# Attention and expert layer on one core: a smaller first routing part, routing moved ahead of attention, late tiles turned in pairs

## The chip, the core and the metric

The kernel runs on one core of a Trainium2 chip. The metric is the device time of one execution in microseconds (us). The five engines that matter are TensorE (PE; its weight loads are PEld), VectorE (DVE), ScalarE (ACT), GpSimd (POOL) and SyncE (SP, which here only issues transfers). Each runs its own program in order, and they wait for one another through semaphores.

## What is computed

The input is x of 8 sequences by 512 tokens by 256 features, in float32. The reference, cut to what matters:

```python
x = x + attention(layernorm(x))     # 16 heads of 16; only the first 16 positions of a sequence attend
x = x + experts(layernorm(x))

def attention(x):                   # three iterations of softmax on 16 x 16 keys per head,
    ...                             # stopped early where the mean change is small; the other rows get the bias ob
def experts(x):
    scores = sigmoid(tokens @ router.T)              # 32 experts in 4 groups of 8
    sfc = scores + bias
    groups = top 2 of the 4 groups by the sum of their two best sfc
    chosen = top 4 experts of those groups
    w = 2.5 * scores[chosen] / sum(scores[chosen])
    y = sum over chosen e of w[e] * down[e](silu(gate[e] x) * up[e] x)
    return y + shared_down(silu(shared_gate x) * shared_up x)
```

## The kernel before

**Tiles.** The 4096 tokens are 32 tiles of 128. Tile 0 holds the 128 rows that attend (16 positions of 8 sequences), and all of attention is done on it. Tiles 1 to 31 need only the bias of attention's output, so their routing and their shared expert can start while attention runs. A program's token number n stands for tile n + 1, and n = 31 is tile 0.

**Before the loop.** For each token tile: DVE adds the bias and takes the statistics (`add_bias`, `moments`, then a reciprocal root, either on POOL by `inverse_root` or on DVE by `newton`); ACT normalises the tile (T in the tables below, `normalise`, L809); PE transposes it (T on PE, `turn`, L965); ACT copies it out of PSUM (L, `keep_turned`, L814); PE multiplies it with the router (L on PE, `logits_of_tile`, L971). When the logits of a part are there, ACT takes the sigmoid (C, `scores`, L818) and DVE chooses groups and experts in six pieces (R, the generator `chosen`, L1318 to L1375), PE counts places with triangular matmuls (X, `rank`, L992 to L1004), and DVE turns the counts into slots (the generator `slots_of`, two more R, L1385 to L1392). Parts are `PARTS`: before, tiles 1 to 8, 9 to 16 and 17 to 31, and tile 0 at the end.

**Staging and moving.** ACT writes four copies of a normalised tile, each row with the number of its pair (S, `stage`, L841 and L843), and POOL scatters the four copies to the slots in DRAM with four indirect DMAs (`move`, L756). There are four staging places, of which a tile n uses place n modulo 4 up to `NARROW`, and from there on only places 2 and 3, because the other two become the first places of the loop's input. A `stage` waits until the earlier move from its place has landed; a `move` waits for its stage and for the slots of its part (`slots_ready`). Tiles that are staged only in the loop stand in `STAGE_IN_LOOP` by the unit at whose start ACT stages them.

**The shared expert** runs for two tiles at a time, in units of gate (G), up (U) and down (D); PE L1016 and L1067, ACT L876 and L880, DVE L1599; DVE adds the result to x (A, L1582).

**Attention** is a chain of 23 steps on PE (`after_dve` waits for DVE or ACT, then a few matmuls): transposes L1090, projections L1100, per-head maps L1107, keys and values L1114 and L1116, then three iterations (L1123, L1133, L1139, exponential on ACT L885 by item E, L1146, copy on ACT L900, L1151, L1158). Three tables written out by hand, `FILL_PE`, `FILL_ACT` and `FILL_DVE`, say which other items each engine does before it waits in each step. On DVE the items of step k stand before it takes what PE gave in step k + 1.

**The loop.** 137 units of 128 slots: SP loads a unit's rows (L599), PE transposes them (L1179), ACT copies (L908), PE does gate and up (L1192), ACT the silu (L913), DVE the product (L1802), PE down (L1205), ACT copies (L923), POOL scatters the result to DRAM (L766). Loads of unit 24 and later wait for the last moves from staging places 2 and 3, and units from 32 on for the move of tile 0 (`moved_last`, n = 31). POOL does 4 scatters before move 29, 5 more before move 30 and 5 more before move 31 (`SOON`). ACT's program in the loop is in order too, so that a stage that waits for a move holds up its unit's silu.

The rule for places and the wait of a move, which the prediction follows:

```python
def move_of(n):
    return n % MOVES if n < NARROW else MOVES // 2 + n % (MOVES // 2)
...
STAGE_IN_LOOP = {0: 25, 2: 26, 5: 27, 8: 28, 11: 29, 15: 30, 18: 31}
...
pool.wait_ge(slots_ready, 1 + [a <= t < b for a, b in PARTS].index(True))
pool.wait_ge(staged, 2 * n + 2)
```

## Time and profile before

| | |
|---|---|
| runs | 442.29, 444.08 and 439.11 us, median 442.29 |
| profiled execution: span, first to last instruction | 441.1 us |
| PE busy | 363.4 us, 82% of the span |
| DVE busy | 303.3 us, 69% |
| POOL busy | 301.9 us, 68% |
| ACT busy | 238.5 us, 54% |
| loop on PE | from 179.7 us (first L1179) to 411 us (last L1205) |

Of the profiled execution the page shows the span and nothing around it; the median of the runs is 1.2 us longer than that span. Times in rows are us from the start of the span. In a timeline row the numbers are the start and the length, then engine, line, operation, tile written and tiles read, and in brackets how long the engine stood idle just before and who released it. Busy shares are averages over two very different halves: the stretch before the loop, where PE, ACT, DVE and POOL hand small pieces to one another, and the loop, where PE works nearly without a gap.

### The profile page before, as it was taken

How to read it: one execution, taken by the hardware profiler on the slowest of the kernel's cores; microseconds unless marked ns; L12 is line 12 of the kernel's file. 1: busy time of each engine (PE TensorE's matmuls, PEld its weight loads, DVE VectorE, ACT ScalarE, POOL GpSimd, SP SyncE). 2: the span in 40 equal slices, each digit the busy share in tenths (PEclk: the TensorE clock that was granted, in tenths of full speed). 3: DMA queues.
4: the chain of work that ended last, by engine and by line, in shares of the span. 5: the costliest groups of instructions: out<-in, count | busy, mean ns of one | idle time of the engine just before them, and what ended most of it. 6: DMA issues, size and time to landing. Idle time of an engine off the chain costs nothing.

```text
span 441.1 us, 9457 instructions
## 1 busy us (share of the span) xinstructions
PE 363.4 (82%) x2368; PEld 295.4 (67%) x2368; DVE 303.3 (69%) x1097; ACT 238.5 (54%) x612; POOL 301.9 (68%) x438
## 2 busy tenths in 40 slices
PE   0468899999788898799959999999999999999200
PEld 0354666757346455588849899999989989998200
DVE  3669995963997965367524468885477847887847
ACT  1454693578564656557725566556555656655100
POOL 5511888677887887877878777777777776666300
PEclk9999996999999999999989999999999999999855
DMA  7990233432228968778965885652798898997796
GB/s 168 250 332 24 90 115 115 155 119 92 111 103 330 397 243 273 266 234 274 291 200 170 274 241 152 186 173 97 255 308 282 293 328 278 340 292 250 264 309 214
DMA packets 47033, 98.01 MB, mean 222 GB/s; under 512 B 8697, under 2 KB 30846, under 8 KB 45696
## 3 DMA queue, kind: packets, MB, share of 16 engines
q1 hardware_dynamic: 33968, 62.70, 45.9%
q0 software_dynamic: 12720, 34.62, 21.1%
q8 instruction: 23, 0.38, 0.4%
q14 instruction: 34, 0.28, 0.2%
q10 hardware_dynamic: 288, 0.03, 0.1%
HBM read 53.93 MB, written 44.57 MB: 223 GB/s over the span
## 4 chain that ended last, share of the span: by engine, by line
PE 63%; DVE 15%; DMA 9%; issue 4%; ACT 3%; POOL 3%; SPq 1%; POOLq 0%; DVEq 0%; ACTq 0%
PE two_banks L1192 24%; PE two_banks L1205 12%; PE two_banks L1016 7%; PE two_banks L1179 6%; PE two_banks L1067 5%; DMA loopb<-slots_dram 3%; PE two_banks L971 3%; DVE x_sb L1816 3%; DMA slots_dram<-loopb,slot_i 2%; PE two_banks L965 2%; DMA gu_w<-pairs_dram 1%; DMA pairs_dram<-routing,loopb 1%; POOL pairs_dram L766 1%; PE two_banks L1151 1%; DVE loopb L1599 1%
## 5 line engine op out<-in xcount | busy, mean ns | idle before, releaser
L756 POOL DMA_INDIRECT slots_dram<-loopb,slot_i x128 | 129.0, 1008 | 49.3 <-issue 25.4
L1192 PE MATMUL two_banks<-routing,staged_w 128*128 128x128 f32 x1096 | 145.8, 276 | 0.1
L1192 PEld LDWEIGHTS two_banks<-routing,staged_w 128*128 128x128 f32 x1096 | 134.1, 193 | 0.4 <-ACT routing L908 0.4
L1205 PE MATMUL two_banks<-dn_w,routing 128*128 x274 | 83.3, 386 | 1.5 <-DVE routing L1802 1.3
L1802 DVE TENSOR_TENSOR routing<-routing,two_banks 128x128 f32<-128x128 f32 x137 | 39.1, 286 | 65.6 <-ACT routing L913 59.2
L1842 DVE COPY staged_w<-gu_w 128x512 f32 x137 | 62.2, 455 | 15.7 <-issue 12.4
L913 ACT ACTIVATE routing<-two_banks 128x128 f32<-128x128 f32 x137 | 38.0, 277 | 57.6 <-PE two_banks L1192 57.5
L1016 PE MATMUL two_banks<-gu_w,sgu_w 128*128 128x512 f32 (+1 forms) x128 | 63.1, 624 | 3.1 <-DVE loopb L1599 2.3
L1179 PE MATMUL two_banks<-ident,loopb 128*128 128x128 f32 x274 | 52.9, 275 | 10.3 <-DMA loopb<-slots_dram 8.9
L908 ACT ACTIVATE routing<-two_banks 128x256 f32<-128x256 f32 x137 | 52.0, 380 | 13.3 <-PE two_banks L1179 13.3
L766 POOL DMA_INDIRECT pairs_dram<-routing,loopb x44 | 45.7, 1038 | 17.4 <-issue 15.3
L1179 PEld LDWEIGHTS two_banks<-ident,loopb 128*128 128x128 f32 x274 | 38.0, 142 | 26.0 <-DMA loopb<-slots_dram 10.7
L1205 PEld LDWEIGHTS two_banks<-dn_w,routing 128*128 128x128 f32 x274 | 41.8, 193 | 3.4 <-issue 3.0
L766 POOL DMA_INDIRECT pairs_dram<-routing,stats x33 | 35.0, 1059 | 9.7 <-issue 7.3
L841 ACT ACTIVATE loopb<-x_sb,shift,rstd 128x1024 f32<-128x1024 f32 x32 | 39.5, 1234 | 2.8 <-DMA slots_dram<-loopb,slot_i 2.7
L1016 PEld LDWEIGHTS two_banks<-gu_w,sgu_w 128*128 128x128 f32 x128 | 24.0, 203 | 25.2 <-issue 18.4
L923 ACT ACTIVATE routing<-two_banks 128x256 f32<-128x256 f32 x77 | 29.6, 384 | 13.9 <-PE two_banks L1205 13.9
L965 PE MATMUL two_banks<-ident,gu_w 128*128 128x128 f32 x62 | 14.8, 337 | 22.2 <-POOL gu_w L736 15.9
L1067 PE MATMUL two_banks<-sdn_w,loopb 128*128 128x256 f32 x124 | 30.2, 386 | 3.2 <-ACT gu_w L880 1.3
L965 PEld LDWEIGHTS two_banks<-ident,gu_w 128*128 128x128 f32 x62 | 9.8, 183 | 28.5 <-POOL gu_w L736 15.8
L1067 PEld LDWEIGHTS two_banks<-sdn_w,loopb 128*128 128x128 f32 x124 | 22.6, 190 | 8.5 <-issue 3.5
L766 POOL DMA_INDIRECT pairs_dram<-sgu_w,loopb x20 | 20.0, 999 | 8.2 <-issue 7.5
(302 smaller groups left out, 514.6 us busy)
## 6 DMA issues: line engine op xcount, KB each, us to landing
loopb<-slots_dram SPq DMA_DIRECT2D x137, 128.5 KB, 2.8
routing<-pairs_dram SPq DMA_DIRECT2D x14, 512.0 KB, 5.3
loopb<-pairs_dram SPq DMA_DIRECT2D x10, 512.0 KB, 4.4
slots_dram<-blank SPq DMA_DIRECT2D x33, 136.0 KB, 27.1
gu_w<-in_gate_up SPq DMA_DIRECT2D x2, 2048.0 KB, 10.7
gu_w<-pairs_dram SPq DMA_DIRECT2D x8, 512.0 KB, 7.8
gu_w<-in_gate_up SPq DMA_DIRECT2D x6, 512.0 KB
x_sb<-in_x SPq DMA_DIRECT2D x2, 1024.0 KB, 13.9
```

What stands on the lines that cost most here:

```text
L756: pool.indirect_dma_start(out=slots_dram, out_offset=bass.IndirectOffsetOnAxis(ap=slot_i[:, at:at + 1], axis=0), in_=xg[:, r, :] if n < TT ...
L766: pool.indirect_dma_start(out=pairs_dram, out_offset=bass.IndirectOffsetOnAxis(ap=(kept_ids[:, u:u + 1] if u < KEPT else xg[:, place_of(u) ...
L841: act.activation(rows_of[:, :, 0:D], x_sb[:, t, :].unsqueeze(1).to_broadcast([P, TOPK, D]), ACT.Identity, bias=shift[:, t:t + 1], scale=rs ...
L908: act.activation(xT[:, u % 2], turn_ps[u % 2], ACT.Copy).then_inc(xT_ready, 1)
L913: act.activation(silu[:, u % 2, 0:I], bank[2 + u % 2][:, 0:I], ACT.Silu).then_inc(silu_done, 1)
L1016: ins = pe.matmul(o[:, 0:n], weights[:, m, c, :], xnT[:, 4 * q:4 * q + n // P, c, :], start=(c == 0), stop=(c == KC - 1))
L1067: ins = pe.matmul(pair_y_ps[:, i, :], pair_hid[:, m, t:t + P], sdn_w[:, m, :], start=(m == 0), stop=(m == 1))
L1179: ins = pe.transpose(turn_ps[u % 2][:, c, :], xg[:, place_of(u), c * P:(c + 1) * P], ident[:, :])
L1192: ins = pe.matmul(bank[2 + u % 2][:, m * P:(m + 1) * P], staged_w[:, u % 2, c, m * I:(m + 1) * I], xT[:, u % 2, c, :], start=(c == 0), sto ...
L1205: ins = pe.matmul(y_ps(u), hid[:, u % 2, 0:P], w, start=True, stop=True)
L1802: dve.tensor_tensor(hid[:, u % 2, 0:I], silu[:, u % 2, 0:I], bank[2 + u % 2][:, I:2 * I], ALU.mult).then_inc(hid_ready, 1)
L1842: dve.tensor_copy(staged_w[:, u % 2].rearrange("p c i -> p (c i)"), gu_w[:, bass.ds(ids[first][u % EIDS], 1)].rearrange("p a c i -> p (a c ...
```

## The change

It alters the lists of parts and the three tables, and a few lines that depend on them. There are now five parts (tiles 1 to 4, 5 to 8, 9 to 16, 17 to 31, and tile 0), so `R0` and `R1` cover four tiles each, `R2` eight, `R3` fifteen, and `R4` tile 0. On PE all of the first three parts' transposes, logits and ranks, and nine gate and up units, stand before attention's first matmul; on DVE, statistics and routing of these parts stand before the copy that attention's first step waits for. The late tiles (n from 16 on) are transposed in pairs, into two PSUM banks in turn. Tiles 25, 26 and 27 are staged before the loop, and 28 to 30 at its units 0, 3 and 6. `NARROW` is 26. The second group's root is asked before attention's rows are multiplied, the third group's root is taken on DVE, and POOL makes the constants of routing first. SP issues the shared down weights ahead of attention's weights and of the last token group.

```diff
-PARTS = [(1, 9), (9, 17), (17, 32)]
+PARTS = [(1, 5), (5, 9), (9, 17), (17, 32)]
-N_CONSTS = 34
+N_CONSTS = 36
+N_FIRST_CONSTS = 25
-NARROW = 24
+NARROW = 26
-STAGE_IN_LOOP = {0: 25, 2: 26, 5: 27, 8: 28, 11: 29, 15: 30, 18: 31}
+STAGE_IN_LOOP = {0: 28, 3: 29, 6: 30, 9: 31}
-ROOTS = [1, 1, *GROUPS_OF_TILES[0:3]]
+ROOTS = [1, 1, *GROUPS_OF_TILES[0:2]]
 FILL_DVE = [
-    "R0 R0 N6 R0 R0 R0 R0 P0 P1 P2 R0 R0 N0 U0 N1 N2 U1",
...
+    "R0 R0 R0 R0 R0 R0 P0 R0 R0 N1 N2 R1 R1 R1 U0 R1 R1 R1 P1 P2 R1 R1 U1 N3 R2 R2 R2 U2 R2 R2 R2 N4 U3 R2 R2 N5",
...
-        logit_ps = [bank[4], bank[5]]
+        logit_ps = [bank[4], bank[6], bank[5]]
...
                     sp.dma_start(sgu_w[:, :, :, :], sh_gate_up).then_inc(shared_w_in, 16)
+                    sp.dma_start(sdn_w[:, :, :], sh_down).then_inc(shared_w_in, 16)
                     sp.dma_start(w4[:, :, :, :], qkvo).then_inc(w4_in, 16)
-            sp.dma_start(sdn_w[:, :, :], sh_down).then_inc(shared_w_in, 16)
...
             def turn(n):
-                turned[0] = n + 1
                 pe.wait_ge(xn_ready, n + 1)
+                if n == LATE_TURNS + 1:
+                    pe.wait_ge(slots_ready, 3)
+                elif n >= 2:
+                    pe.wait_ge(xnT_ready, [m for m in turned if turn_banks[m] == turn_banks[n]][-1] + 1)
                 if n >= LATE_TURNS:
-                    pe.wait_ge(xnT_ready, n)
                     wait_if(pe, logits_kept, (n - LATE_TURNS) // LATE_LOGITS)
-                elif n >= 2:
-                    pe.wait_ge(xnT_ready, n - 1)
+                turned.append(n)
...
-            pe.wait_ge(scores_done, 2)
+            pe.wait_ge(scores_done, 3)
...
             statistics(0)
             centre_row(at_d, at_c)
+            add_bias(1)
             shifts(*GROUPS_OF_TILES[0])
-            statistics(1)
+            moments(1)
+            ask_root(*GROUPS_OF_TILES[1])
...
             shifts(*GROUPS_OF_TILES[1])
-            statistics(2)
+            add_bias(2)
             dve.wait_ge(attw_in, 32)
-            dve.wait_ge(consts_made, N_CONSTS)
+            dve.wait_ge(consts_made, N_FIRST_CONSTS)
```

Three places show how instructions stand now.

On ACT, around the first exponential of attention (L885 before, L889 now), before the change; L841 with L843 is a stage, here that of n = 11:

```order
L826 ACT_TABLE_LOAD
L826 ACTIVATE table_out<-half 128x1
L885 ACTIVATE routing<-routing 128x512
L826 ACT_TABLE_LOAD
L826 ACTIVATE table_out<-half 128x1
L900 ACTIVATE routing<-two_banks 128x512
L814 ACTIVATE gu_w<-two_banks 128x256
L880 ACTIVATE gu_w<-two_banks 128x512
L841 ACTIVATE loopb<-x_sb,shift,rstd 128x4x256
L843 ACTIVATE loopb<-pair_ids 128x4
```

And the same place now, where L845 with L847 is a stage, here of n = 15:

```order
L880 ACTIVATE loopb<-two_banks 128x512
L884 ACTIVATE gu_w<-two_banks 128x512
L830 ACT_TABLE_LOAD
L830 ACTIVATE table_out<-half 128x1
L889 ACTIVATE routing<-routing 128x512
L830 ACT_TABLE_LOAD
L830 ACTIVATE table_out<-half 128x1
L904 ACTIVATE routing<-two_banks 128x512
L884 ACTIVATE gu_w<-two_banks 128x512
L845 ACTIVATE loopb<-x_sb,shift,rstd 128x4x256
L847 ACTIVATE loopb<-pair_ids 128x4
```

Before, the stages of n = 0 to 10 stand ahead of the first exponential, now those of n = 0 to 14, and n = 15 is the first behind it.

On DVE, after attention's keys and values (dn_w and routing from PSUM, L1699 and L1703), before the change:

```order
L1699 TENSOR_TENSOR dn_w<-two_banks,head_mask 128x1024 x2
L1703 TENSOR_TENSOR routing<-two_banks,quad_mask 128x4x64 x4
L1599 TENSOR_TENSOR loopb<-loopb,two_banks 128x512
L1390 MAX top<-routing 128x8 x8
L1392 TENSOR_SCALAR slot_i<-top 128x32
L1731 TENSOR_TENSOR routing<-two_banks,row_sb 128x256
L1732 TENSOR_TENSOR routing<-routing,row_sb 128x256
```

And the same place now:

```order
L1706 TENSOR_TENSOR dn_w<-two_banks,head_mask 128x1024 x2
L1710 TENSOR_TENSOR routing<-two_banks,quad_mask 128x4x64 x4
L1323 TENSOR_TENSOR routing<-routing,row_sb 128x480
L1328 TENSOR_TENSOR gu_w<-routing 128x240
L1329 TENSOR_TENSOR gu_w<-routing 128x240
L1335 TENSOR_TENSOR gu_w<-gu_w 128x120
```

Before, the second part's slots and the first iteration (L1731) follow the values; now the fifteen tiles of the fourth part (L1323 on 480 scores) follow them at once, and the first iteration stands behind that part's choice.

On PE, where attention's first transposes stand (L1090 before, L1095 now), before the change:

```order
L992 MATMUL two_banks<-gu_w,ones_b 128x256
L994 MATMUL two_banks<-gu_w,lower 128x256
L965 MATMUL two_banks<-ident,gu_w 128x128 x4
L1016 MATMUL two_banks<-gu_w,sgu_w 128x512 x2
L971 MATMUL two_banks<-rt_w,gu_w 128x32 x4
L1090 MATMUL two_banks<-ident,routing 128x128 x4
```

And now:

```order
L997 MATMUL two_banks<-gu_w,ones_b 128x256
L999 MATMUL two_banks<-gu_w,lower 128x256
L1002 MATMUL two_banks<-gu_w,ones_b 128x32
L1004 MATMUL two_banks<-gu_w,ones_b 128x32
L1021 MATMUL two_banks<-gu_w,sgu_w 128x512 x2
L1095 MATMUL two_banks<-ident,routing 128x128 x4
```

Before, attention began behind the first part's rank (L992 and L994); now it begins behind the rank of the third part, which also takes the totals (L1002 and L1004).

## Rows read from the trace of the kernel before

**Rows 1.** What PE waited for from 178 us on: total, times, longest
```profile
PE two_banks L1179 <- DMA loopb<-slots_dram: 8.9, 4, 5.5
```

**Rows 2.** Chain that ended last, from 214 us: start, length, what
```profile
223.37 2.43 DMA slots_dram<-loopb,slot_i
226.28 2.28 DMA loopb<-slots_dram
...
229.29 1.71 PE two_banks L1192 x8
...
238.69 2.43 DMA slots_dram<-loopb,slot_i
...
244.20 0.89 PE two_banks L1192 x8
245.75 0.89 PE two_banks L1192 x8
```

**Rows 3.** Timeline of POOL: start, length, what
```profile
41.95 2.99 POOL L756 DMA_INDIRECT slots_dram<-loopb,slot_i  x1 [14.73 <-DVE slot_i L1392]
...
133.81 1.15 POOL L756 DMA_INDIRECT slots_dram<-loopb,slot_i  x1 [1.76 <-DVE slot_i L1392]
...
176.51 0.96 POOL L756 DMA_INDIRECT slots_dram<-loopb,slot_i  x1 [1.38 <-issue]
...
180.53 0.96 POOL L756 DMA_INDIRECT slots_dram<-loopb,slot_i  x1 [0.19 <-issue]
```

**Rows 4.** Timeline of ACT
```profile
15.12 0.60 ACT L809 ACTIVATE gu_w<-x_sb,shift,rstd 128x256 f32<-128x256 f32 x1 [11.92 <-DVE shift L1274]
...
99.58 0.63 ACT L885 ACTIVATE routing<-routing 128x512 f32<-128x512 f32 x1
...
102.77 0.60 ACT L900 ACTIVATE routing<-two_banks 128x512 f32<-128x512 f32 x1 [1.04 <-PE two_banks L1146]
...
111.50 0.60 ACT L818 ACTIVATE routing<-routing 128x480 f32<-128x480 f32 x1
...
185.05 1.24 ACT L841 ACTIVATE loopb<-x_sb,shift,rstd 128x1024 f32<-128x1024 f32 x1 [0.86 <-DMA slots_dram<-loopb,slot_i]
```

**Rows 5.** Timeline of PE at the loop's start: gate and up of unit 4
```profile
187.76 1.06 PE L1192 MATMUL two_banks<-routing,staged_w 128*128 128x128 f32 x8
```

**Rows 6.** Timeline of DVE up to 62 us
```profile
28.34 0.42 DVE L1318 TENSOR_TENSOR routing<-routing,row_sb 128x256 f32<-128x256 f32 x1 [2.70 <-ACT routing L818]
...
37.04 0.16 DVE L1565 TENSOR_REDUCE staged_w<-local_sb 128x2 f32<-128x32 f32 x1
...
39.47 0.41 DVE L1385 TENSOR_TENSOR routing<-two_banks,first_slot 128x256 f32<-128x256 f32 x1
...
41.55 2.28 DVE L1281 TENSOR_TENSOR x_sb<-x_sb,row_sb 128x2048 f32<-128x2048 f32 x1
...
44.47 2.70 DVE L1288 BATCH_NORM_STATS2 stats<-x_sb 128x6 f32<-128x256 f32 x8
...
50.55 0.17 DVE L1555 SCALAR_TENSOR_TENSOR shift<-mv,rstd 128x8 f32<-128x8 f32 x1
```

**Rows 7.** Timeline of DVE from 62 us
```profile
75.53 0.41 DVE L1695 TENSOR_TENSOR routing<-two_banks,row_sb 128x256 f32<-128x256 f32 x1
...
80.47 0.42 DVE L1693 TENSOR_TENSOR routing<-routing,row_sb 128x256 f32<-128x256 f32 x1
...
83.66 2.36 DVE L1699 TENSOR_TENSOR dn_w<-two_banks,head_mask 128x1024 f32<-128x1024 f32 x2
...
112.78 0.66 DVE L1318 TENSOR_TENSOR routing<-routing,row_sb 128x480 f32<-128x480 f32 x1
...
125.86 0.66 DVE L1599 TENSOR_TENSOR loopb<-loopb,two_banks 128x512 f32<-128x512 f32 x1
...
129.09 0.65 DVE L1385 TENSOR_TENSOR routing<-two_banks,first_slot 128x480 f32<-128x480 f32 x1
```

**Rows 8.** The page, costliest groups: the shared expert's down matmuls
```profile
L1067 PE MATMUL two_banks<-sdn_w,loopb 128*128 128x256 f32 x124 | 30.2, 386 | 3.2 <-ACT gu_w L880 1.3
```

141 lines of the change are left out of this document (82 added, 59 removed), and 64 rows, old and new, of tables (FILL_ACT, FILL_PE).

## The prediction

> **What bounds the kernel now.** I read the waits of PE in the loop first, then the chain that ended last, then POOL's timeline, then ACT's and DVE's. PE works almost without a gap in the loop; from 178 us on its only large wait is for input rows, 8.9 us in four places, the longest 5.5 [rows 1]. The chain shows whose fault that is. Unit 24's load is issued at 226.28, when the first DMA of move 30 has landed (223.37 + 2.43), and unit 32's follows the last DMA of move 31, which starts at 238.69 [rows 2]. So up to unit 31, whose gate and up start at 244.20, the loop is paced by POOL's moves; behind it every unit takes 1.55 us (245.75 - 244.20) and nothing but small waits is left. The kernel's time is therefore the start of unit 31 plus 441.1 - 244.2 = 196.9 us, and I ask only what the change does to that start.
>
> POOL's moves begin at 41.95, when the first slots are known, and the seventeenth (n = 16) at 133.81, again released by slots, 1.76 us after POOL fell idle [rows 3]. From there nine moves end at 180.53 + 0.96 = 181.49, so 47.7 us, or 5.2 each and one pause of 1.2 (the 1.38 at 176.51) where a move narrows to two places. They have landed when ACT's stage at unit 2 starts, 185.05, so 3.6 us later [rows 3, 4]. Gate and up two units on, of unit 4, start at 187.76, 2.7 us behind that stage [rows 5].
>
> **The change part by part.** *An earlier first part.* First normalised tile: 15.12 [rows 4]; with routing's constants alone ahead of the root I put it 1.4 us earlier (an estimate, between 0 and 3). Eight tiles took 28.34 - 15.12 = 13.2 us to their scores [rows 4, 6], 1.65 each, so four take 6.6: scores at 20.3. DVE has by then a group's bias to add (2.28, the row at 41.55 [rows 6]) and is free at 21.0. The six pieces took 37.04 - 28.34 = 8.7 us for eight tiles [rows 6], and for fifteen 125.86 - 112.78 = 13.1 less one shared product of 0.6, so 12.5 [rows 7]; on that line four take 6.5. Slots took 41.55 - 39.47 = 2.1 for eight [rows 6], for fifteen 133.81 - 0.3 - 129.09 = 4.4 less a product, so 3.7 [rows 3, 7]; four take 1.2. With 1.3 of preparation between, POOL starts near 30.5, 11.5 us sooner than at 41.95.
>
> *Routing ahead of attention.* DVE now does in one run, from 21.0, before the copy that attention's first step waits for: choices of 4, 4 and 8 tiles (6.5 + 6.5 + 8.7), their slots (1.2 + 1.2 + 2.1), the preparation (39.47 - 37.04 = 2.4), statistics and roots of two groups (50.55 - 44.47 = 6.1 each), one bias (2.3), four shared products (4 x 0.65) and some six short counts (1.5, an estimate). That is 47.2 us, to 68.2. The third part's scores come from PE and ACT and I allow 1.5 us of waiting for them (0 to 6): 69.7. Only then is the normalisation of tiles 17 to 24 possible.
>
> Behind it stand the copy (0.6), a bias of seven tiles (2.0), six projection copies (1.5; by rows of smaller and larger tiles 1.0 to 2.5), statistics of seven tiles (5.4), a product (0.65), the keys' norm (80.47 + 0.42 - 75.53 = 5.4 [rows 7]), a product and an addition (1.35), keys and values (2.36 [rows 7] and four small ones, 3.6): 20.5 us. In between DVE waits for the projections: PE has two late tiles to turn, which can't start before 69.7, two down products of 8 x 30.2 / 124 = 1.95 each [rows 8] with a copy by ACT between them, and 24 matmuls, and is done near 78, where DVE is ready at 72.3. I charge 5.8. Keys and values are there at 96.0.
>
> What this adds is a wait that the kernel didn't have. The fourth part, tiles 17 to 31, stands on DVE ahead of the first iteration, but its last logits stand on PE behind the first iteration's matmuls: two transposes, a down product, two logits, a transpose, a down product, a logit (3.9 for the two products, 3 for the rest, 1 for hand-overs with ACT). So DVE stands idle for some 10 us, with the whole of attention queued behind it. ACT adds a copy, a table load and the sigmoid (0.60 [rows 4]), 2.3 in all: scores of part four at 106.2. From there to its slots: 12.5 + 0.65, the iteration's query norm (4.3; at most the 5.4 of the keys'), 0.65, 3.7, so 21.8: slots at 128. Before they were there for 133.81.
>
> *More tiles staged early.* Of the stages 15 stand ahead of the first exponential, before 11; but the exponential itself moves from 99.58 [rows 4] to behind the fourth part's slots. Stage 15 stands behind it on ACT: after the slots come 2.1 us of DVE, the exponential and the copy of its transpose (102.77 + 0.60 - 99.58 = 3.8, of which 1.04 was a wait for PE [rows 4], so 2.75), a copy of 0.5, the stage 1.35. It is ready at 134.7. POOL, 11.5 us ahead at its start, has used up stages 0 to 14 by about 120 and waits 15 us. Then it needs 5.2 for move 15: n = 16 starts at 140, 6 us later than before.
>
> *Stages in the loop.* Unit 0 now stages n = 28, which needs move 26 landed; before, unit 2 needed only move 24. Eleven moves: 47.7 + 2 x 5.2 = 58.1, landing 3.6: 201.7. Everything else that the loop's start needs is earlier: attention's end (some 50 us behind slots), PE's shared work, SP's loads, whose first two places wait for moves 24 and 25 now; they land 5 and 10 us before move 26. If that cover went they would cost that much. Gate and up of unit 2 start 2.7 later, 204.4. Before, 27 units from 187.76 to 244.20 took 56.4, less 6.6 of waits and 0.8 for a half-rate restart, so 49.0 [rows 1, 2, 5]; 29 units take 3.1 more and, with two stages fewer in them, some 1.5 less: 50.6. Unit 31 starts at 255.0, against 244.20: +10.8. POOL's own end no longer decides: 14 moves and 9 scatters from 140 bring move 30 to about 230, and unit 24 gets there at 241.
>
> The pairs of late transposes, the order of SP's weight loads and POOL's constants I cost at nothing: they lie beside DVE's run of 47 us, which sets the pace there. Were DVE not the slowest, PE and ACT would be, with the 1.5 and 5.8 us above as what shows of them.
>
> Sum: 441.1 + 10.8 = 451.9 on the span, and 1.2 by which the median of the runs lies above it: 453.
>
> PE stands idle for some 4 us before the late tiles; after 5.5 us of waiting in the loop the same eight matmuls took 1.71 instead of 0.89 [rows 1, 2], and 2 of the 5.8 us are for that. The Trainium skill (TensorE: Matmul & The Clock Gate, section HAM oscillation — how this bites in real kernels) says that gaps in matmul work send the array back to half rate each time; the row at 229.29 agrees. By that rule for every gap the sum would be some 455, and with no loss at all 451. For a move's landing the skill (DMA: Bandwidth & Descriptors, section Anatomy of one DMA) fits 2.0 us and a term for the bytes, by which a move of 139 KB would land in 2.3 us, an estimate; here 3.6 passed, so I keep 3.6, and by the page the sum would be 452.
>
> **The rivals.** *The head start is carried through.* If stages keep up, moves run from 30.5 on without a pause and unit 31 starts 11.5 us earlier: 441.1 - 11.5 + 1.2 = 431. For it speaks that waits for moves are the loop's only large ones [rows 1]; against it that the stage of n = 15 and the fourth part's slots stand where they stand in ACT's and DVE's order. It would need that part's scores by 94, which is less than the DVE work ahead of them alone.
>
> *The waits that I added are hidden.* Without 1.5, 5.8 and 1.5 of the hand-overs, scores of part four come at 97.4, n = 16 at 131.2, unit 31 at 246.2: 444.3, no change that can be told. This is the lower end of my sum, and DVE's rows make it firm.
>
> *Half-rate matmuls and blocked stages.* If the third part's scores come 6 us late and the projections at half rate, part four's scores come at 112 to 113: 460. It belongs to the slower side, as does my forecast.
>
> That the change doesn't do what it says holds in one point: the fourth part isn't routed ahead of attention's work but inside its first iteration.
>
> **How the numbers follow.** A measurement of this kernel tells 1%, 4.4 us, from no change. Slower by more than that, with the forecast and the half-rate case: 0.70. Within 1%, mostly the hidden waits: 0.17. Faster, the head start carried: 0.13. The range leaves out the carried head start and the far end of the half-rate case: 441 to 462.
>
> **What would show it.** Right: the first move near 30.5; DVE idle for about 10 us just before its product of 128x480 with the bias row, released by ACT's sigmoid; POOL idle for 10 to 18 us before the move of n = 15, released by ACT's stage; n = 16 near 140; at unit 0 ACT waiting for moves to land, to about 202; no wait over 2 us for units 24 and 32; unit 31 near 255. Wrong: n = 16 moved before 130, or the loop started before 190, or attention's end and not the moves holding up unit 0.

## The result and the profile after

| | before | after |
|---|---|---|
| median of the runs, us | 442.78 (439.11 to 444.08, 4 runs) | 468.36 (468.00 to 470.12, 4 runs) |
| ratio to before, 95% interval | 1 | 1.0612 (1.0552 to 1.0672) |
| span of the profiled execution, us | 441.1 | 468.4 |
| start of unit 31's gate and up, us | 244.20 | 271.18 |
| from there to the span's end, us | 196.9 | 197.2 |

The changed kernel is slower by 25.6 us; the forecast was +10.8. The last two lines say where to look: behind unit 31 nothing changed, so all of it (271.18 - 244.20 = 27.0 in the profiles) arises ahead of unit 31. What follows goes by that start. Medians are of all runs, while ratios and their intervals compare only executions within 1.5% of the fastest of their kernel.

PE's waits from 204 us on, engine, line and releaser, then us in total, times, longest. They answer to [rows 1]:

```profile
PE two_banks L1184 <- DMA loopb<-slots_dram: 4.1, 2, 3.3
PE two_banks L1210 <- DVE routing L1809: 3.6, 2, 3.2
```

The 8.9 us of waiting for rows have shrunk to 4.1, and these lie at units 0 and 1, not at units 24 and 32: the loop is no longer paced by moves, it starts late. Unit 31 comes 271.18 - 210.79 = 60.4 us behind unit 0. The wait for DVE's L1809 is unit 0's product, held up by the stage of n = 28 in ACT's program. The chain that ended last shows it (it answers to [rows 2]; start, length, what):

```profile
213.43 2.71 DMA slots_dram<-loopb,slot_i
216.35 1.05 issue
217.78 0.30 DVE routing L1809
218.21 1.22 PE two_banks L1210 x2
```

POOL's timeline, which answers to [rows 3]: first move, move of n = 15, of n = 16, of n = 20 and of n = 23.

```profile
30.84 1.23 POOL L760 DMA_INDIRECT slots_dram<-loopb,slot_i  x1 [12.73 <-ACT loopb L847]
...
141.27 0.96 POOL L760 DMA_INDIRECT slots_dram<-loopb,slot_i  x1 [11.11 <-ACT loopb L847]
...
146.57 0.96 POOL L760 DMA_INDIRECT slots_dram<-loopb,slot_i  x1 [0.19 <-issue]
...
170.04 0.96 POOL L760 DMA_INDIRECT slots_dram<-loopb,slot_i  x1 [2.91 <-ACT loopb L847]
...
194.18 0.96 POOL L760 DMA_INDIRECT slots_dram<-loopb,slot_i  x1 [8.98 <-ACT loopb L847]
```

POOL starts 11.1 us sooner than before (41.95) and is 12.8 us behind at n = 16 (133.81 before). Then it stands twice more, each time for a stage.

ACT's timeline, which answers to [rows 4]: the first normalised tile, the fourth part's sigmoid, the first and the last exponential, the stage of n = 23 (the third row from the end), tile 0's normalisation (attention is over) and the stage of n = 28, which waits for a move to land.

```profile
13.85 1.09 ACT L813 ACTIVATE gu_w<-x_sb,shift,rstd 128x256 f32<-128x256 f32 x2 [10.65 <-DVE shift L1279]
...
111.62 0.60 ACT L822 ACTIVATE routing<-routing 128x480 f32<-128x480 f32 x1
...
136.14 0.63 ACT L889 ACTIVATE routing<-routing 128x512 f32<-128x512 f32 x1 [1.13 <-DVE routing L1749]
...
182.52 0.63 ACT L889 ACTIVATE routing<-routing 128x512 f32<-128x512 f32 x1 [0.58 <-DVE routing L1749]
...
192.06 1.23 ACT L845 ACTIVATE loopb<-x_sb,shift,rstd 128x1024 f32<-128x1024 f32 x1
...
198.39 0.60 ACT L808 ACTIVATE staged_w<-x_sb,shift,rstd 128x256 f32<-128x256 f32 x1 [2.17 <-DVE shift L1779]
...
216.25 1.24 ACT L845 ACTIVATE loopb<-x_sb,shift,rstd 128x1024 f32<-128x1024 f32 x1 [5.90 <-DMA slots_dram<-loopb,slot_i]
```

In the trace of before, the row of ACT that answers to the last but one is this, attention's end there:

```profile
163.49 0.60 ACT L804 ACTIVATE staged_w<-x_sb,shift,rstd 128x256 f32<-128x256 f32 x1 [2.05 <-DVE shift L1772]
```

So attention takes 198.39 - 136.14 = 62.3 us from its first exponential, and took 163.49 - 99.58 = 63.9 [rows 4]. It begins 36.6 us later and ends 34.9 later. What that stretch holds shows in the windows (us, then busy time and instructions of PE, PEld, DVE, ACT and POOL, granted clock, DMA share, GB/s), first of before, then of after:

```profile
99.58:163.49 63.91, 56.45 (x320) 34.43 (x319) 48.20 (x201) 38.84 (x64) 51.99 (x93) 1.00 0.57 218
```

```profile
136.14:198.39 62.25, 48.24 (x277) 28.27 (x275) 33.79 (x110) 32.84 (x55) 39.02 (x71) 1.00 0.56 208
```

DVE lost 14.4 us of work from attention (the fourth part's routing, now ahead of it), PE 8.2, and attention is as long as it was. DVE's timeline tells why; it answers to [rows 6, 7]: the last row of attention's keys and values, the fourth part's first row and its slots, two steps of attention, attention's last addition, and tile 0's first row.

```profile
99.62 1.41 DVE L1710 TENSOR_TENSOR routing<-two_banks,quad_mask 128x256 f32<-128x256 f32 x4
...
112.26 0.66 DVE L1323 TENSOR_TENSOR routing<-routing,row_sb 128x480 f32<-128x480 f32 x1 [11.23 <-ACT routing L822]
...
133.85 0.22 DVE L1397 TENSOR_SCALAR slot_i<-top 128x60 int32<-128x60 f32 x1
...
152.27 0.43 DVE L1738 TENSOR_TENSOR routing<-two_banks,row_sb 128x256 f32<-128x256 f32 x1 [7.17 <-PE two_banks L1128]
...
170.54 0.26 DVE L1754 RECIPROCAL staged_w<-two_banks 128x16 f32<-128x16 f32 x1 [9.51 <-PE two_banks L1156]
...
194.73 0.42 DVE L1774 TENSOR_TENSOR x_sb<-two_banks,routing 128x256 f32<-128x256 f32 x1 [0.94 <-PE two_banks L1173]
...
204.74 0.19 DVE L1323 TENSOR_TENSOR routing<-routing,row_sb 128x32 f32<-128x32 f32 x1 [5.28 <-ACT routing L822]
```

In the trace of before, the row that answers to the first of these is this:

```profile
85.93 1.41 DVE L1703 TENSOR_TENSOR routing<-two_banks,quad_mask 128x256 f32<-128x256 f32 x4
```

So the 36.6 us by which attention's first exponential comes later fall into two pieces. Keys and values are done at 101.03, where they were done at 87.34: 13.7 us, gathered behind the routing of the first three parts. From there to the exponential are 35.1 us (101.03 to 136.14), where there were 12.2: 22.9 us more, for DVE's wait of 11.23 and the fourth part's choice, which now stand in between.

DVE stands idle for 7.2 and 9.5 us in the middle of attention, for PE. PE is not idle then, as its timeline shows (its end answers to [rows 5]):

```profile
93.79 3.52 PE L1121 MATMUL two_banks<-routing,dn_w 128*128 128x256 f32 x8
...
143.62 1.99 PE L1072 MATMUL two_banks<-sdn_w,loopb 128*128 128x256 f32 x8 [0.62 <-DVE loopb L1604]
146.39 1.97 PE L1072 MATMUL two_banks<-sdn_w,loopb 128*128 128x256 f32 x8 [0.78 <-ACT gu_w L884]
148.19 3.60 PE L1021 MATMUL two_banks<-gu_w,sgu_w 128*128 128x512 f32 x8
151.63 0.61 PE L1128 MATMUL two_banks<-loopb,routing 128*128 128x128 f32 x4
...
199.04 0.44 PE L970 MATMUL two_banks<-ident,staged_w 128*128 128x128 f32 x2 [4.34 <-ACT staged_w L808]
199.31 3.25 PE L1072 MATMUL two_banks<-sdn_w,loopb 128*128 128x256 f32 x8
202.35 0.89 PE L976 MATMUL two_banks<-rt_w,routing 128*128 128x32 f32 x4
...
210.79 2.05 PE L1197 MATMUL two_banks<-routing,staged_w 128*128 128x128 f32 x8 [0.86 <-ACT routing L912]
```

Between DVE's output of an iteration and the matmul that attention needs next (L1128 at 151.63) stand two shared down products and two shared gate and up products, from 143.62 on. In before such products stood beside DVE's routing; now DVE has nothing beside them. At the end there are 12.4 us from attention's end to unit 0 (198.39 to 210.79): tile 0's transpose, a down product in front of its logits, its choice on DVE. In before unit 0's gate and up stand here:

```profile
180.65 1.16 PE L1192 MATMUL two_banks<-routing,staged_w 128*128 128x128 f32 x8
```

That is 17.2 us behind attention's end (163.49), and unit 31 came 63.6 behind unit 0, where it now comes 60.4. So of the 27.0 us attention's end accounts for 34.9, and the two stretches behind it give back 4.8 and 3.2.

### The profile page after: what moved, and what is told of

It is laid out like the page before. It is cut to its first block, busy times and chain, and to the rows that moved or that the text cites. A ratio compares the mean times of both kernels' runs of the same rounds, so it can differ in the third digit from the quotient of the medians.

```text
span 468.4 us, 9499 instructions
## 1 busy us (share of the span) xinstructions
PE 373.8 (80%) x2370; PEld 302.3 (65%) x2370; DVE 310.7 (66%) x1139; ACT 239.5 (51%) x610; POOL 297.5 (64%) x439
## 4 chain that ended last, share of the span: by engine, by line
PE 45%; DMA 4%; issue 2%; DVE 1%; POOL 1%; SPq 1%; ACT 0%; POOLq 0%; DVEq 0%; ACTq 0%
PE two_banks L1197 25%; PE two_banks L1210 13%; PE two_banks L1184 6%; DMA gu_w<-pairs_dram 2%; DVE x_sb L1823 1%; DMA pairs_dram<-routing,loopb 1%; POOL pairs_dram L770 1%; SPq L627 1%; DMA slots_dram<-loopb,slot_i 1%; PE two_banks L1030 0%; PE two_banks L1080 0%; PE two_banks L1037 0%; POOLq L784 0%; DVEq L286 0%; ACT sdn_w L927 0%
## 5 line engine op out<-in xcount | busy, mean ns | idle before, releaser
L760 POOL DMA_INDIRECT slots_dram<-loopb,slot_i x128 | 127.5, 996 | 79.6 <-ACT loopb L847 57.8
L1197 PE MATMUL two_banks<-routing,staged_w 128*128 128x128 f32 x1096 | 147.9, 279 | 0.9 <-ACT routing L912 0.9
L1197 PEld LDWEIGHTS two_banks<-routing,staged_w 128*128 128x128 f32 x1096 | 136.3, 195 | 1.3 <-ACT routing L912 1.2
L1809 DVE TENSOR_TENSOR routing<-routing,two_banks 128x128 f32<-128x128 f32 x137 | 39.2, 286 | 59.1 <-ACT routing L917 51.1
L1849 DVE COPY staged_w<-gu_w 128x512 f32 x137 | 63.1, 462 | 12.2 <-issue 12.2
L770 POOL DMA_INDIRECT pairs_dram<-routing,loopb x44 | 44.2, 1005 | 21.0 <-issue 20.7
L845 ACT ACTIVATE loopb<-x_sb,shift,rstd 128x1024 f32<-128x1024 f32 x32 | 39.4, 1233 | 7.1 <-DMA slots_dram<-loopb,slot_i 7.1
L1072 PE MATMUL two_banks<-sdn_w,loopb 128*128 128x256 f32 x124 | 33.2, 415 | 3.8 <-ACT gu_w L884 2.3
L1072 PEld LDWEIGHTS two_banks<-sdn_w,loopb 128*128 128x128 f32 x124 | 24.3, 206 | 10.5 <-issue 5.8
```

The source lines that it names most:

```text
L760: pool.indirect_dma_start(out=slots_dram, out_offset=bass.IndirectOffsetOnAxis(ap=slot_i[:, at:at + 1], axis=0), in_=xg[:, r, :] if n < TT ...
L770: pool.indirect_dma_start(out=pairs_dram, out_offset=bass.IndirectOffsetOnAxis(ap=(kept_ids[:, u:u + 1] if u < KEPT else xg[:, place_of(u) ...
L845: act.activation(rows_of[:, :, 0:D], x_sb[:, t, :].unsqueeze(1).to_broadcast([P, TOPK, D]), ACT.Identity, bias=shift[:, t:t + 1], scale=rs ...
L1072: ins = pe.matmul(pair_y_ps[:, i, :], pair_hid[:, m, t:t + P], sdn_w[:, m, :], start=(m == 0), stop=(m == 1))
L1197: ins = pe.matmul(bank[2 + u % 2][:, m * P:(m + 1) * P], staged_w[:, u % 2, c, m * I:(m + 1) * I], xT[:, u % 2, c, :], start=(c == 0), sto ...
L1809: dve.tensor_tensor(hid[:, u % 2, 0:I], silu[:, u % 2, 0:I], bank[2 + u % 2][:, I:2 * I], ALU.mult).then_inc(hid_ready, 1)
```

## The experiments

Two theories stood at the start. **M**: POOL's moves, fed by ACT's stages, still set the loop's start, as forecast; the surprise is only in stages that come late. **P**: attention's end sets it, delayed by the order of PE's, ACT's and DVE's programs; moves decide little.

**Stages of n = 15 and 16 ahead of the first exponential.**

```diff
 FILL_ACT
-    "G7 S13 S14",
+    "S13 S14 S15 S16 G7",
-    "D7 S15 S16",
+    "D7",
```

> The changed kernel with the stages of n = 13 to 16 ahead of a silu and of the first exponential on ACT instead of behind them. Theory M (the forecast: POOL's moves set the loop's start, and what holds them up is the stage of n = 15): n = 16 is moved when the fourth part's slots are there, at 134 instead of 146.6, and unit 31 starts some 12 us earlier: 456 us. Theory P (PE's work before the loop, attention's steps and the shared expert's products between them, sets the loop's start, and the later stages hang on attention's steps): n = 16 at 134 all the same, but the move of n = 23 still waits for its stage at 192, and the time stays at 468 (466 to 470).

Measured: 468.03 (ratio to before 1.0581, 1.0532 to 1.0630). The move of n = 16 starts at 133.62, as early as in before, and the median gains nothing, as P expected. The move of n = 23 still waits for its stage:

```profile
194.78 0.96 POOL L760 DMA_INDIRECT slots_dram<-loopb,slot_i  x1 [8.99 <-ACT loopb L847]
```

**All stages sooner**, so that moves wait less for them: each of n = 15 to 26 one or more steps of attention earlier in ACT's table. Four waits of POOL for a stage are left from n = 16 on, the longest 2.40 us.

```diff
 FILL_ACT
-    "D7 S15 S16",
-    "G9 S17",
-    "D8 D9 G10 S18",
+    "D7 S17",
+    "G9 S18",
+    "D8 D9 G10 S19",
...
-    "D12 D13 S23 S24",
-    "G15 S25",
-    "T31 L31 D14 C4 Z0 D15 S26 S27",
+    "D12 D13 S26",
+    "G15",
+    "T31 L31 D14 C4 Z0 D15 S27",
```

> The same, and every later stage one to three places further ahead on ACT, so that POOL's moves run without a pause from 134: move 26 lands at about 194. Theory M: the stage at unit 0 waits for nothing after 194, unit 31 starts 16 to 20 us earlier: 448 to 452 us. Theory P: PE's last down product before the loop still ends near 204.4 and attention near 198; unit 0 starts its gate and up at 207.5 instead of 210.8 and unit 2 at 212 instead of 219.6: 458 to 463 us.

Measured: 465.00 (1.0523, 1.0452 to 1.0594). The stage of n = 28 doesn't wait any more (209.15), and still unit 0 starts no sooner. Its rows are there; what it waits for are its weights, which DVE copies behind tile 0's choice (a row of DVE, a row of PE; in the changed kernel this copy starts at 210.26):

```profile
211.18 0.77 DVE L1849 COPY staged_w<-gu_w 128x512 f32 x2 [0.75 <-issue]
```

```profile
211.71 2.05 PE L1197 MATMUL two_banks<-routing,staged_w 128*128 128x128 f32 x8 [4.66 <-issue]
```

Unit 31 comes at 267.96, 3.2 sooner: that is all that M is worth here, 3.4 of 25.6 us by the medians, whose intervals overlap. The result lies 2 us above what P had expected: attention's end came no sooner (DVE's L1779 at 199.13, against 198.19 in the changed kernel), and tile 0's choice stands behind it.

**Half of the shared work**, on top of that: it leaves out half of the matmuls of the shared gate and up from unit 10 on and of the shared down for units 8 to 13, those that stand among attention's steps.

```diff
-                for c in range(KC):
+                for c in range(KC if i < 10 else 1):
...
-                            for m in range(2):
+                            for m in range(1 if 8 <= j < 14 else 2):
```

> The kernel of e2 with half of PE's matmuls left out in the shared expert's gate and up from unit 10 on and in its down products 8 to 13 (some 17 us of PE's work between attention's iterations; that part of the shared expert's sum is missing from the output). Theory P, PE's fill stands between attention's steps: attention ends 8 to 14 us earlier than in e2 (184 to 190 instead of 198), and the loop starts as much earlier: 446 to 453 us. Rival A, attention's chain is paced by DVE, ACT and its table loads: attention still ends at 195 to 198, and the time is within 3 us of e2's. Theory M: within 3 us of e2's as well, at 448 to 452.

Measured: 456.91 (1.0337, 1.0275 to 1.0398), 8.1 less than with the whole work. Attention's end on DVE and unit 0 on PE:

```profile
193.01 0.16 DVE L1779 SCALAR_TENSOR_TENSOR shift<-mv,rstd 128x1 f32<-128x1 f32 x1
```

```profile
205.31 2.05 PE L1197 MATMUL two_banks<-routing,staged_w 128*128 128x128 f32 x8 [4.13 <-issue]
```

Attention ends 6.1 us sooner than with the whole work and unit 0 starts 6.4 sooner, still 12.3 behind it. So PE's products between the steps do lengthen attention, and the loop's start follows attention's end one to one. Attention's end had been expected to move by 8 to 14 us and moved by 6.1, so that the time stayed above the 446 to 453 us of P.

**The early staging alone**, put into the kernel before.

```diff
-NARROW = 24
+NARROW = 26
-STAGE_IN_LOOP = {0: 25, 2: 26, 5: 27, 8: 28, 11: 29, 15: 30, 18: 31}
+STAGE_IN_LOOP = {0: 28, 3: 29, 6: 30, 9: 31}
 FILL_ACT
-    "D15",
+    "D15 S25 S26 S27",
```

> The kernel before with one part of the change alone: the two lower staging places given up from n = 26 instead of 24, tiles 25 to 27 staged ahead of the loop and 28 at unit 0. By the forecast's terms: move 26 has landed at 195.5, unit 2's gate and up start at 198 instead of 183.5, unit 31 at 248.8 instead of 244.2: 447 us, slower by 1%. Rival: the waits for rows at units 24 and 32 (8.9 us) go in full and nothing else comes: 436 to 442 us.

Measured: 444.11 (1.0063, 1.0024 to 1.0101). The stage at unit 0 waits as the forecast's step for it said:

```profile
191.04 1.24 ACT L841 ACTIVATE loopb<-x_sb,shift,rstd 128x1024 f32<-128x1024 f32 x1 [7.62 <-DMA slots_dram<-loopb,slot_i]
```

Unit 31 starts at 246.97, 2.8 later than before. In this order of the programs attention ends early enough, and the wait that M names is there, at a smaller price than expected: unit 31 was to come 4.6 us later and the time to be 447.

**Late tiles ahead of the shared products** on PE, with all stages sooner.

```diff
 FILL_PE
-    "T26 T27 G6 L26 L27",
-    "T28 T29 D4 L28 L29 T30 D5 L30 U6 G7 U7 G8 X3",
+    "T26 T27 L26 L27",
+    "T28 T29 L28 L29 T30 L30 G6 D4 D5 U6 G7 U7 G8 X3",
```

> The kernel of e2 (465.0 us) with a gate and two down products of the shared expert moved behind the last late tiles on PE and ACT, so that the fourth part's scores come sooner (sigmoid at 111 to 112 so far, DVE idle for 11.2 us before it). Theory P (attention's end plus tile 0's routing sets the loop's start, and attention starts behind the fourth part's slots): sigmoid at 107 to 108, slots, first exponential and attention's end each some 4 us earlier: 460 to 462 us. Theory M (the last landed move sets the start): slots and n = 16 also 4 us earlier, but the stage at unit 0 waited for nothing in e2, so no change: 463 to 467.

Measured: 465.53 (1.0542, 1.0501 to 1.0583), no gain, where P had expected 460 to 462. The sigmoid does come sooner, at 105.31 rather than 110.08, but then DVE waits in the middle of the choice for the shared product U6, which PE now does later:

```profile
113.52 0.69 DVE L1604 TENSOR_TENSOR loopb<-loopb,two_banks 128x512 f32<-128x512 f32 x1 [4.35 <-PE two_banks L1021]
```

The slots stand at 131.95 against 132.49. A wait taken away at one place in a table came back at the next.

**Tile 0's logits ahead of the down product** behind attention, with all stages sooner.

```diff
 FILL_PE
-    "T31 D14 L31 D15",
+    "T31 L31 D14 D15",
```

> The kernel of e2 with tile 0's logits ahead of the last down products on PE, and its sigmoid ahead of their copies on ACT. In the changed kernel, e2 and e3 alike unit 0's gate and up start 12.3 to 12.4 us behind the last addition of tile 0's statistics, with 3.3 us of a down product and a copy in between. Theory P: attention's end stays at 199, unit 0 starts 3 to 5 us earlier (207 to 208.5 instead of 211.7): 460 to 462 us. Theory M, or any other wait as the last one at unit 0: no change, 464 to 466.

Measured: 465.63 (1.0546, 1.0505 to 1.0588). Tile 0's choice begins at 202.77 rather than 205.75, and unit 0 at 210.77, 0.9 sooner, held up by ACT's copies next. The median shows none of it; P had expected 460 to 462.

**Attention's first iteration ahead of the fourth part's routing**, on all three engines, with stages where POOL needs them. This kernel also spreads the shared products over more of attention's steps, and has tile 0's logits ahead of the down product. On DVE:

```diff
 FILL_DVE
-    "R3 R3 U6 R3 R3 R3 R3",
     "",
-    "U7 R3 R3",
-    "U8",
-    "A1 A2",
-    "U9 A3",
+    "",
+    "",
+    "U6 R3 R3 R3 U7 R3 R3 R3",
+    "R3 R3",
+    "U8 A1 A2 A3",
+    "U9",
```

> The changed kernel with attention's first scores ahead of the fourth part's choice on DVE (they fit into its 11 us of idle time), the shared expert's products spread over more of attention's steps, the stages as early as in e2, tile 0 first as in e6. Theory P1, attention is late because it starts behind the fourth part's slots: first exponential near 118 instead of 136, slots still at 132 to 134, attention's end at 177 to 182 instead of 198, then the last landed move (194) decides: 444 to 449 us. Theory P2, PE's shared products between attention's steps set its pace whatever its start: attention's end at 188 to 193, 453 to 459 us.

Measured: 457.94 (1.0315, 1.0259 to 1.0372). The first exponential comes at 116.32 rather than 136.14, the fourth part's slots at 133.26, no later than in the changed kernel, and attention's end (DVE's L1778) at 186.23, between what P1 (177 to 182) and P2 (188 to 193) had expected. Then PE waits for rows, whose loads stand on SP behind loads of weights that wait for a late addition to x:

```profile
203.08 1.12 PE L1183 MATMUL two_banks<-ident,loopb 128*128 128x128 f32 x4 [7.37 <-DMA loopb<-slots_dram]
```

**The same with the last additions to x sooner**, the late tiles first on PE, and stages shifted to match.

```diff
 FILL_DVE (against the kernel above)
-    "U12",
+    "U12 A10",
     "",
-    "U13",
+    "U13 A11",
...
-    "V0 U15 A10",
-    "R4 R4 R4 R4 R4 R4 A11",
+    "V0 U15",
+    "R4 R4 R4 R4 R4 R4",
```

> The kernel of e7 (457.9 us; unit 0 waited 7.4 us for rows, because SP had them behind expert weights that waited for the twelfth addition to x, which that kernel had put behind tile 0's routing) with that addition sooner, the stages of n = 20 to 27 one or two places sooner, and the late tiles ahead of three of the shared expert's products as in e5. Theory P1: sigmoid at 106 to 108, slots of the fourth part at 128 to 130, attention's end at 180 to 183, unit 0 at 190 to 194, unit 31 at 244 to 248: 441 to 446 us, about the kernel before. Theory P2, PE's shared products set the pace: attention's end no sooner than the 186 of e7, unit 0 at 196 or later, 447 to 452.

Measured: 450.91 (1.0183, 1.0139 to 1.0227): 17.5 of the 25.6 us are back. Unit 0 starts at 201.26, unit 31 at 255.09, with no wait over 0.5 us for rows. Attention ends at 191.71, later than in the kernel above, and the time lies in the range of P2, in which PE's shared products set attention's pace, and not in that of P1. The slots come at 134.32, later than expected: a shared product at the half clock stands ahead of attention's step L1143, and DVE waits 7.6 us there. Two rows of PE, and attention's end on DVE:

```profile
107.53 3.76 PE L1020 MATMUL two_banks<-gu_w,sgu_w 128*128 128x512 f32 x4
111.22 1.96 PE L1143 MATMUL two_banks<-dn_w,routing 128*32 128x256 f32 x16
```

```profile
191.71 0.16 DVE L1778 SCALAR_TENSOR_TENSOR shift<-mv,rstd 128x1 f32<-128x1 f32 x1
```

**That product moved behind the step.**

```diff
 FILL_PE
-    "T30 L30 G6",
-    "D4 D5 U6 G7",
+    "T30 L30",
+    "G6 D4 D5 U6 G7",
```

> The kernel of e9 (450.9 us) with one gate product of the shared expert behind attention's first score matmuls instead of ahead of them: there it ran at half rate, 3.76 us, and DVE waited 7.6 us. Slots of the fourth part at 129 to 131 instead of 134.3, attention's end at 187 to 189 instead of 191.9, unit 0 at 196 to 199 instead of 201.3: 445 to 449 us. If PE's sum of work before the loop decides and not the order of its pieces: within 2 us of e9.

Measured: 451.26 (1.0195, 1.0141 to 1.0249). Slots at 130.58, unit 0 at 198.06 and unit 31 at 252.90 in the profile, 2.2 sooner, but the median is that of the kernel above: missed. Single executions of this kernel lie between 447.91 and 453.37.

**Unread matmuls in three of PE's waits**, on top of that (W12 and W16 are 12 and 16 matmuls whose result nobody reads).

```diff
 FILL_PE
-    "D2 T16 T17 D3",
+    "D2 W12 T16 T17 D3",
...
-    "U7 X3 D6 G8",
+    "U7 W16 X3 D6 G8",
...
-    "T31 L31 D14 D15",
+    "W16 T31 L31 D14 D15",
```

> The kernel of e13 with matmuls that nobody reads (12, 16 and 16 of 128 by 512 in bf16) in three places where PE waits 4 to 5 us for DVE or ACT: ahead of the first late tile, of the fourth part's rank and of tile 0. Theory H, the half rate behind each wait is a cause of its own: granted clock near 1 in the stretches behind the three waits, the products behind them at 1.9 instead of 3.5 to 3.8 us, unit 0 some 4 to 6 us earlier than in e13: 440 to 444 us. Rival: PE only waits longer elsewhere; within 2 us of e13, or slower where the added matmuls outlast the wait.

Measured: 453.08 (1.0221, 1.0174 to 1.0268). Behind the last of the three waits the granted clock is now 1.00, where it was 0.57 (the column ahead of the DMA share, and the product behind it; first the kernel above, then this one):

```profile
188.00:194.00 6.00, 4.16 (x12) 3.33 (x13) 2.31 (x20) 3.95 (x6) 5.06 (x10) 0.57 0.69 211
...
191.38 3.76 PE L1071 MATMUL two_banks<-sdn_w,loopb 128*128 128x256 f32 x8
```

```profile
188.00:194.00 6.00, 4.56 (x23) 2.70 (x21) 2.47 (x17) 3.38 (x5) 5.06 (x11) 1.00 0.67 208
...
192.13 1.97 PE L1075 MATMUL two_banks<-sdn_w,loopb 128*128 128x256 f32 x8
...
199.27 1.13 PE L1200 MATMUL two_banks<-routing,staged_w 128*128 128x128 f32 x8 [2.52 <-issue]
```

The product takes 1.97 instead of 3.76, and unit 0 starts at 199.27, not before 198.06: attention ends 1.4 us later than in the kernel above (189.85 against 188.43), and from there to unit 0, with tile 0's choice on DVE in between, it takes 9.4 us, where it took 9.6. The rival, within 2 us of that kernel or slower, is what came out. At the other two places the clock behind the added matmuls rose little (down products still of 3.65 and 3.27 us), so this run decides for the loop's start alone.

**Fewer scatters ahead of the last moves**, in the kernel before.

```diff
-SOON = {TT - 3: 4, TT - 2: 9, TT - 1: 14}
+SOON = {TT - 3: 2, TT - 2: 5, TT - 1: 9}
```

> The kernel before with 2, 5 and 9 scatters ahead of moves 29, 30 and 31 instead of 4, 9 and 14. The forecast's first step: up to unit 31 the loop of the kernel before is paced by POOL's moves, so that moves 30 and 31, 5 and 6.5 us earlier, take away the waits of 5.5 and 1.1 us for units 24 and 32 and their half-rate restart: 435 to 437 us, faster by 1.2 to 1.6%. If the loop is paced by something else behind that, or the later scatters hold up units 22 to 31: within 1%, 440 to 445.

Measured: 442.41 against 442.11 in the same comparison (0.9977, 0.9942 to 1.0013): nothing, where 435 to 437 had been expected from the forecast's first step. In the profiled execution, at 446.18 us one of the longer ones, unit 31 does start sooner, at 239.86 against 244.20. Behind it PE waits 6.1 us for rows in three places, where before it waited 0.9 in one:

```profile
318.51 0.69 PE L1179 MATMUL two_banks<-ident,loopb 128*128 128x128 f32 x2 [3.27 <-DMA loopb<-slots_dram]
```

So an earlier start of unit 31 isn't paid out in full. The chain of that execution goes there through POOL's scatters of results: the last of them starts at 313.64, its DMA takes 4.30 us from 314.93 on, and loads behind it wait. That POOL, which does moves and scatters one after the other, is the next limit is an argument from this chain, and whether the shorter executions lose the gain in the same place isn't shown.

**The first two parts of four tiles alone**, put into the kernel before, with before's order of attention.

```diff
-PARTS = [(1, 9), (9, 17), (17, 32)]
+PARTS = [(1, 5), (5, 9), (9, 17), (17, 32)]
 FILL_DVE
-    "R0 R0 N6 R0 R0 R0 R0 P0 P1 P2 R0 R0 N0 U0 N1 N2 U1",
+    "R0 R0 N6 R0 R0 R0 R0 P0 R0 R0 R1 R1 R1 R1 R1 R1 P1 P2 R1 R1 N0 U0 N1 N2 U1",
```

> The kernel before with its own order of work and one part of the change alone: the first eight tiles routed as two parts of four. POOL's first move at 31 to 33 instead of 41.95. Theory: the head start is worth nothing, since n = 16 waits for the slots of tiles 17 to 31 as before, and DVE pays about 4.6 us more for two small parts (6.5 + 6.5 + 1.2 + 1.2 against 8.7 + 2.1): n = 16 at 134 to 138, 442 to 447 us. The forecast's rival of a head start carried through: 431 to 436.

Measured: 448.38 (1.0130, 1.0090 to 1.0171). POOL's first move starts at 35.08, 6.9 sooner than in before, and n = 16 at 136.28, 2.5 later: the head start is used up before the fourth part's slots, which come later than in before. The kernel is 5.7 us slower, just above the 442 to 447 expected: in the profile unit 31 starts 2.7 us later (246.91), and behind it PE waits once more for rows, 3.3 us.

**The changed kernel with before's staging.**

```diff
-NARROW = 26
+NARROW = 24
-STAGE_IN_LOOP = {0: 28, 3: 29, 6: 30, 9: 31}
+STAGE_IN_LOOP = {0: 25, 2: 26, 5: 27, 8: 28, 11: 29, 15: 30, 18: 31}
 FILL_ACT
-    "G15 S25",
-    "T31 L31 D14 C4 Z0 D15 S26 S27",
+    "G15",
+    "T31 L31 D14 C4 Z0 D15",
```

> The changed kernel with the staging of the kernel before (the two lower places given up from n = 24 on, tiles 25 to 31 staged in the loop from unit 0 on). Theory P (attention's end and tile 0's routing set the loop's start): unit 0's gate and up at 210 to 212 as now, unit 2 some 4 us earlier since its stage needs only move 24, and the last seven moves, all in the loop, give that back at units 24 and 32: 465 to 470 us, no change. Theory M (a move's landing sets the start): the stage at unit 0 needs move 23 instead of 26, 11 us less: 456 to 460 us.

Measured: 477.40 (1.0812, 1.0708 to 1.0917), a miss: 9.0 us more than the changed kernel. Unit 0 starts at 212.59 and unit 31 at 277.86, 6.7 later than in the changed kernel: now PE waits for moves in the loop again, as in before [rows 1], for the rows of units 24 and 32 (total from 205 us on, times, longest):

```profile
PE two_banks L1184 <- DMA loopb<-slots_dram: 8.7, 3, 6.0
```

**The order alone**: that kernel, with one first part of eight tiles, as in before.

```diff
-PARTS = [(1, 5), (5, 9), (9, 17), (17, 32)]
+PARTS = [(1, 9), (9, 17), (17, 32)]
 FILL_DVE
-    "R0 R0 R0 R0 R0 R0 P0 R0 R0 N1 N2 R1 R1 R1 U0 R1 R1 R1 P1 P2 R1 R1 U1 N3 R2 R2 R2 U2 R2 R2 R2 N4 U3 R2 R2 N5",
+    "N1 N2 R0 R0 R0 R0 R0 R0 P0 R0 R0 U0 P1 P2 U1 N3 R1 R1 R1 U2 R1 R1 R1 N4 U3 R1 R1 N5",
```

> The changed order of work alone: eight tiles in the first part and the staging as in the kernel before, routing ahead of attention and late tiles in pairs as in the changed kernel. POOL starts near 38. If the parts of the change add up (first parts +5.7 us by e10, early staging +1.9 by e4, 25.6 in all), the order costs 18 us: 459 to 463 us, with the first exponential near 132 to 134 and attention's end at 193 to 196. Rival: the loss comes from the parts acting together, and the order alone costs less than 8 us: below 451.

Measured: 480.05 (1.0862, 1.0770 to 1.0953), a miss: 459 to 463 had been expected if the parts add up. Attention ends at 200.31 and unit 0 starts at 213.40. The order of the programs, with all else of the change that is neither parts nor staging, costs 38 us by itself; on top of it the early staging gives back 9, and the parts of four some 2.6, which these intervals don't tell from nothing.

## Why the forecast had the direction and not the size

| step | forecast | measured |
|---|---|---|
| first normalised tile | 13.7 | 13.85 |
| first move | 30.5 | 30.84 |
| DVE idle ahead of the fourth part | some 10 | 11.23 |
| scores of the fourth part (DVE's first row) | 106.2 | 112.26 |
| its slots | 128 | 133.85 |
| move of n = 16 | 140 | 146.57 |
| attention's end | 178 (128 + 50) | 198.39 |
| stage at unit 0 | 201.7 | 216.25 |
| unit 31 | 255.0 | 271.18 |
| from unit 31 to the end | 196.9 | 197.2 |

The mechanism that the forecast was built on is there, each part with its row: the head start (30.84), DVE's new wait for the sigmoid (11.23; the row of [rows 7] that it answers to, at 112.78, has no wait), POOL's wait for the stage of n = 15 (11.11, forecast 15; it had waited 12.14 for that of n = 13 too, and was through n = 14 at 130.0, not 120), the stage at unit 0 that waits for a move's landing, and a tail that stays what it was.

**The step that failed** is "Everything else that the loop's start needs is earlier: attention's end (some 50 us behind slots)". No row stood behind the 50. The rows of before had the answer: from the first exponential to the end 63.9 us. The forecast's own slots at 128, with the 2.3 us from slots to the exponential (133.85 to 136.14), would have put attention's end at 130.3 + 63.9 = 194.2. From there to unit 0 are 12.4 in the changed kernel, from unit 0 to unit 31 at least 56.3 (211.71 to 267.96, the run with all stages sooner), to the median 198.1: 461.0. The slots came 5.9 later than forecast, which makes 466.9, against 468.4 measured. That attention's end sets unit 0 is shown twice: with the stage at unit 0 no longer waiting, unit 0 started no sooner, and with half of the products among attention's steps its end moved by 6.1 us and unit 0 by 6.4. The 17.5 us that the kernel with the first iteration ahead of the fourth part's routing gives back are not attention's end alone: of the 16.1 in its profile (unit 31 at 255.09 instead of 271.18) attention's end gives 6.5 (191.71 instead of 198.19), the stretch from there to unit 0 gives 3.1, and the one from unit 0 to unit 31 gives 6.6.

The direction came out, but mostly by another path than the one forecast: with the forecast's own path relieved the kernel is still 22 us slower than before. To that extent the direction was luck.

**The first step**, that the time is unit 31's start and 196.9 us, held for the changed kernel (197.2). It is no rule: with fewer scatters ahead of the last moves unit 31 came sooner and the median stayed.

**The slots' 5.9 us** are a term mis-sized. 5.0 of them had gathered when the keys and values were done (101.03, the end of DVE's L1710, against 96.0). The late tiles' normalisation was free at 72.7 and not at 69.7, since DVE had waited for PE in three places, 4.6 us, where 1.5 had been allowed; and between there and the keys and values it waited 5.1 and 2.7 us for PE, where 5.8 had been charged. In the second of these waits stand the matmuls of keys and values at the half clock (L1121: eight in 3.52 us, 1.89 in before; the granted clock of 92 to 98 us is 0.72). The wait for the fourth part's scores, 11.23 instead of 10.2, adds one more. This is the rival of half-rate matmuls and blocked stages, whose scores "come at 112 to 113": it was nearer than the forecast, and still undersized at 460, as it had the same attention.

**The eleven moves** were taken to run without a break. They stood 2.91 and 8.98 us for stages, as ACT does the stages of n = 20 and 23 behind steps of attention. That is real, and worth only 3.4 us here, since attention, behind whose steps these stages stand, comes nearly as late.

**The head start carried through** (431) is refuted by the move of n = 16, which came 12.8 us later and not sooner; put into the kernel before, the head start cost 5.7 us. **The hidden waits** (444) are refuted by DVE's waits for PE, 4.6 and 7.8 us, and by its 11.23 idle microseconds. Of the things named as showing the forecast wrong, the last, that attention's end and not the moves holds up unit 0, is what happened, for all but the 3.4 us of the medians.

**The early staging** costs something in the kernel before, as the forecast had it (unit 31 2.8 us later, the median 1.9 higher), and its sign turned with the new order: without it the changed kernel is 9.0 slower. The parts' effects don't add: 5.7 and 1.9 alone on the old order, and 38 for the new order with neither.

**Why the new order costs so much** is told by the two windows above. In before, DVE does 48.2 us of work during attention's 63.9, and now 33.8 during 62.3. What went out of that stretch stands in front of it, in a line. The Trainium skill (Perfetto Trace Analysis, section Optimization Strategy under Identifying Performance Opportunities) says that performance may be improved by interleaving stages whose busiest engine differs. Before did that with DVE's routing and PE's products, and the runs agree: the kernel that puts attention's first iteration back ahead of the fourth part's routing is 14.1 us faster than the one with all stages sooner (465.00 to 450.91). That kernel has other changes too, the shared products spread over more steps and tile 0's logits first among them, so not all of the 14.1 belongs to the iteration; attention's end came 7.4 us sooner (199.13 to 191.71).

**The clock.** Over the stretch ahead of the loop PE is granted less than before. First 13.70 to 178.30 of before, then 13.70 to 204.50 of after, columns as above:

```profile
13.70:178.30 164.60, 142.03 (x694) 92.80 (x694) 124.72 (x528) 99.67 (x184) 115.93 (x204) 0.98 0.53 185
```

```profile
13.70:204.50 190.80, 150.68 (x696) 96.86 (x696) 125.34 (x540) 99.72 (x180) 114.75 (x213) 0.92 0.46 159
```

About as many matmuls (694 and 696 in the rows) take 8.7 us more, and PE stands idle for 17.5 us more (190.80 - 150.68 against 164.60 - 142.03). By the rule of the Trainium skill that the forecast weighed (TensorE: Matmul & The Clock Gate, section HAM oscillation — how this bites in real kernels) gaps in matmul work bring the half rate back each time, and these rows agree: 4.34 us of waiting for tile 0, then 3.25 for a down product of 1.97. How much of the 25.6 us the clock is isn't settled. At the loop's start it is nothing by itself, as the unread matmuls showed in the kernel in which they were tried.

**What stays open:** why the profiles' gains of 1 and 2 us (tile 0's logits first, the last of the kernels with the first iteration ahead) don't show in the medians. The stretch from unit 31 to the end alone differs between 194.3 and 199.6 us in the profiles of the kernels with the changed order, so single profiles can hardly tell such a gain. Open are also how much the half clock ahead of the keys costs, and what holds the best of these kernels 8.1 us above before. The parts of four alone cost 5.7 and the staging 1.9 on the old order, but since parts don't add here that is an argument and not a measurement. No kernel tried here beats the one before.
